# Exact scores with queries on partitions and DMA-turned exponents, in a transformer block on eight cores

## The chip, the cores and the metric

The kernel runs on all 8 cores of one Trainium2 chip. Each core computes 256 tokens (a half of one sequence of 512) and needs the keys and values of its whole sequence; no core talks to another. The metric is the device time in microseconds of the slowest core. Engines: PE is TensorE (matrix products), PEld its weight loads, DVE VectorE, ACT ScalarE, POOL GpSimd, SP the engine that here only issues DMAs.

## The reference, cut to what matters

```python
x = x + _layernorm(_L0_attn_ref(_layernorm(x), ...))      # x: 4 x 512 x 128
x = x + _layernorm(_L0_ffn_ref(_layernorm(x), ...))
# _L0_attn_ref: D=128, H=16 heads of HD=64
q, k, v = (_ln(x, s, b) @ W + bias  for q, k and v)       # each 128 -> 1024, split in 16 heads
scores = jnp.einsum('bhqd,bhkd->bhqk', q, k) / SMAX       # SMAX = sqrt(128)
p = jax.nn.softmax(scores + mask, axis=-1)                # mask: -999 at (first query, last key) only
att = jnp.einsum('bhqk,bhkd->bhqd', p, v)
h = att @ Wo + bo + x
m = gelu(_ln(h) @ W1 + b1) @ W2 + b2;  return m + h
# _L0_ffn_ref: silu(x w1) * (x w2), two 512x512 layers with gelu, then w3
```

The weights of q and k are eight times the usual size, so the scores are large and the maximum of each query must be subtracted before the exponent.

## The kernel before

The tokens are normalised, turned (features on partitions) and multiplied by the weights. The heads go in 8 pairs; `A_B` are the two heads of a pair, which lie on partitions 0 to 63 and 64 to 127 of the pair's keys and queries. To be exact enough, keys, queries and exponents are held as a high half (rounded) and a low half (what is left): `kh`/`kl`, `qh`/`ql`, `phi`/`plo`. High halves come from ACT, low ones from DVE or POOL. A product then takes three matmuls: high x high, low x high, high x low.

A pair before the change needs two kinds of scores. `scores(j, t)` multiplies high halves only, with 128 queries on partitions and 512 keys in a row (L296); DVE takes each query's maximum of it (`maxima`, L818), PE turns the maxima into a row (`turn_maxima`, L308), DVE adds a constant (`shift_rows`, L825). `shifted(j, g)` then makes the exact scores with keys on partitions: `shifts` (L322) starts the sum with the negated maxima, L336 adds the three products. ACT takes the exponent (`exp`, L622, 128x1024) and its f16 high half (L630), POOL the low half (L738; DVE does the last ones, L857 and L905). With keys on partitions, the exponents can be used at once as weights of `values(j, h)` (L358 to L360, 24 matmuls a head), whose last column sums them. DVE divides (`normalise`, L830 and L834), PE turns the result (L388), DVE applies the value scale and bias (`attention_out`, L840), and `project` (L399) multiplies it by Wo. `values_hi` (L637, ACT) and `values_lo` (L846, DVE) split the eight value tiles ahead of the loop. In spare places DVE runs `low_halves` (L853), which looks at the weights of the last block, and ACT rounds those weights (L643).

Each engine runs its own list in the order written; the lists meet in counting semaphores. PE's loop takes, in step i: keys(i+2), scores(i+1, 0), shifted(i, 0), scores(i+1, 1), shifted(i, 1), queries(i+2), values(i-1). PSUM has 8 banks of 128x512; the table of banks is the constants `ST`, `SC`, `KQ`, `PV`: 0 to 3 exact scores, 4 and 5 rough scores, 6 keys and queries, 7 the attention product.

Of the kernel before, what the change touches and what calls it, by code (L numbers as in the profile page):

```python
# [42 lines left out]
P_SHIFT = 4 * math.log(2.0) * ROOT  # L43
# [46 lines left out]

def build(nc, a, out):
    with ExitStack() as stack:
# [3 lines left out]
        def sem(name):  # L96
# [7 lines left out]
        ident_r = tensor("ident_r", [P, P], F32R)  # L104
# [10 lines left out]
        k_row = tensor("k_row", [P, S], F32R)  # L115
        base = tensor("base", [P, OWN_TOKENS])
# [21 lines left out]
        neg = [tensor(f"neg{u}", [P, QT, P], F32R) for u in range(2)]  # L138
        shift = [tensor(f"shift{u}", [P, OWN_TOKENS], F32R) for u in range(2)]
        p32 = [tensor(f"p32_{g}", [P, 2, 2, OWN_TOKENS]) for g in GROUPS]  # L140
        phi, plo = ([tensor(f"{n}{u}", [P, 2, 2, 2, OWN_TOKENS], F16) for u in range(2)] for n in ("phi", "plo"))
# [12 lines left out]
        f32, sg = (w[:].rearrange("p h t n -> p (h t) n") for w in p32)  # L154
# [11 lines left out]
                 "half_set ident_set constants_set neg_zeroed v_asked v_rooted z_made z_turned zk_made zq_made zkh_made zqh_made "  # L166
                 "zkl_made zql_made zv_made wkh_made wqh_made wkl_made wql_made ones_set bound_parts bound_out v_scales_set "
                 "v_out v_hi v_lo k_out q_out kh_made kl_made qh_made ql_made "
                 "sc_out max_twice max_made max_turned shift_made st_out exp_made phi_made phi_dve plo_pool plo_dve pv_out recip_made norm_made att_turned att_made "
# [3 lines left out]
        s = {n: sem(n) for n in names}  # L173
        asked, rooted = ({k: sem(f"{n}_{k}") for k in NORMS} for n in ("asked", "rooted"))
# [11 lines left out]
        def queries_at(j):  # L186

            return ps[:, PV if j < 2 else KQ, 0:OWN_TOKENS]

        def value_bank(n):  # L190
            return n % ST_BANKS if n < LAST_TILE else PV

        def pv_at(j):

            return ps[:, PV if j < LAST else SC, 0:PV_END].rearrange("p (h t w) -> p h t w", h=2, w=V1)

        STEPS = range(PAIRS + 1)
# [16 lines left out]
        with nc.Block() as block:  # L214
            @block.sync
            def _(sp):
# [5 lines left out]
                for g in range(FFN_GROUPS):  # L222
                    sp.dma_start(wf[:, g, :], a["wf"][:, g, :]).then_inc(s["ffn_in"], 16)
                sp.dma_start(wo[:], a["wo"]).then_inc(s["wo_in"], 16)
                sp.dma_start(w1m[:], a["w1m"]).then_inc(s["mlp_in"], 16)
                sp.dma_start(w2m[:], a["w2m"]).then_inc(s["mlp_in"], 16)
                sp.wait_ge(s["res_made"], 1)
# [4 lines left out]
            def _(pe):  # L232
# [5 lines left out]
                def keys(j):  # L238
                    if j == 0:
                        pe.wait_ge(s["wk_in"], 16)  # L240
                        pe.wait_ge(s["zk_made"], 1)
                        pe.matmul(ps[:, KQ, :], wk[:, tile(0)], zk[:], start=True, stop=True).then_inc(s["k_out"], 1)
                        return
# [3 lines left out]
                    pe.wait_ge(s["ql_made"], j)  # L247
                    w = tile(j)
                    split_product(ps[:, KQ, :], ((wkh[:, w], zkh[:]), (wkl[:, w], zkh[:]), (wkh[:, w], zkl[:])))\
                        .then_inc(s["k_out"], 1)  # L250

                def queries(j):
# [7 lines left out]
                    pe.wait_ge(s["ql_made"], j)  # L260
                    if j >= 2:
                        pe.wait_ge(s["kl_made"], j + 1)
                    w = tile(j)
# [3 lines left out]
                def value_tile(n):  # L267

                    if n == LAST_TILE:
                        pe.wait_ge(s["ql_made"], 2)  # L270

# [3 lines left out]
                    if ST_BANKS <= n < LAST_TILE:  # L275
                        pe.wait_ge(s["v_lo"], n - ST_BANKS + 1)
# [779 lines left out]
```

## Time and profile before

| | us |
|---|---|
| time, median of 3 runs | 114.1 (112.53 to 114.4) |
| the profiled execution, whole | 113.75 |
| its span, first to last instruction, slowest core | 111.8 |
| busy on it: PE, DVE, ACT, POOL | 94.5, 81.1, 67.6, 50.4 |

The page shows one execution on the slowest core: the busy time of each engine, and the chain of work followed back from the last instruction. A timeline gives the start and length of each instruction in us from the span's start; a group gives the count of a kind, its busy sum and the mean of one in ns, and after a second bar the idle time before it with what ended that. Instructions of an engine overlap by a little, so that the distance between two starts is less than the first one's length.

### The profile page before, as it was taken

What the parts mean: (1) busy time and instruction counts of PE and PEld (TensorE: products, weight loads), DVE (VectorE), ACT (ScalarE), POOL (GpSimd) and SP (SyncE); (2) the same over time, 40 slices, a digit from 0 to 9 for tenths busy, and PEclk for the clock granted to TensorE, in tenths of its full rate; (3) what the DMA queues carried; (4) which work ended last, traced back from release to release, by engine and by line L of the source; (5) the groups of instructions that cost most, each with busy time, mean ns of one, the idle gap of its engine ahead of it and who ended that gap; (6) DMA issues with size and microseconds to landing.
All of it is one profiled execution on the core that took longest, in us unless ns stands there. A gap on an engine that the chain in (4) does not pass through costs nothing.

```text
span 111.8 us, 2509 instructions; the slowest of 8 cores (109.7 to 111.8 us)
## 1 busy us (share of the span) xinstructions
PE 94.5 (85%) x1004; PEld 73.2 (65%) x1004; DVE 81.1 (73%) x174; ACT 67.6 (60%) x95; POOL 50.4 (45%) x48
## 2 busy tenths in 40 slices
PE   0498995998796799999999999988999979899920
PEld 0496433546556669787887888887838429789810
DVE  0555579659839979797988999888365663956962
ACT  4037873353986839689695959899106934842400
POOL 3147892000494563939577685270032222623520
PEclk9999999589999999999999999999999999999995
DMA  2999999810000000000000000000000000000001
GB/s 67 287 299 159 326 368 289 215 63 6 0 0 0 3 6 0 6 0 3 6 0 0 6 0 0 6 0 0 6 0 0 0 0 0 0 6 0 3 6 47
DMA packets 3180, 6.10 MB, mean 55 GB/s; under 512 B 352, under 2 KB 1120, under 8 KB 3168
## 3 DMA queue, kind: packets, MB, share of 16 engines
q1 hardware_dynamic: 2880, 5.77, 18.3%
q8 instruction: 9, 0.15, 0.5%
q10 hardware_dynamic: 288, 0.16, 0.5%
q14 instruction: 3, 0.02, 0.1%
HBM read 5.80 MB, written 0.13 MB: 53 GB/s over the span
## 4 chain that ended last, share of the span: by engine, by line
PE 52%; DVE 23%; ACT 7%; issue 6%; POOL 4%; DMA 3%; POOLq 1%; DVEq 0%; ACTq 0%
PE ps L336 9%; PE ps L412 5%; PE ps L235 5%; DVE neg L818 4%; PE ps L296 4%; PE ps L277 4%; DVE val L846 3%; DMA given<-in_given 3%; PE ps L322 3%; PE ps L358 3%; PE ps L359 2%; PE ps L360 2%; PE ps L505 2%; PE ps L511 2%; POOL plo L738 2%
## 5 line engine op out<-in xcount | busy, mean ns | idle before, releaser
L738 POOL TENSOR_TENSOR plo<-p,phi 128x1024 f16<-128x1024 f32 x14 | 30.0, 2142 | 27.4 <-ACT phi L630 25.2
L818 DVE TENSOR_REDUCE neg<-ps 128x2 fp32r<-128x1024 f32 x16 | 19.6, 1224 | 2.5 <-PE ps L299 2.4
L622 ACT ACTIVATE p<-ps 128x1024 f32<-128x1024 f32 x16 | 16.2, 1020 | 8.1 <-PE ps L336 8.1
L630 ACT ACTIVATE phi<-p 128x1024 f16<-128x1024 f32 x15 | 15.9, 1057 | 1.1
L358 PE MATMUL ps<-val,phi 128*128 128x65 f16 x112 | 11.7, 193 | 0.1
L359 PE MATMUL ps<-val,phi 128*128 128x64 f16 x112 | 11.7, 194 | 0.0
L360 PE MATMUL ps<-val,plo 128*128 128x65 f16 x112 | 11.6, 192 | 0.0
L358 PEld LDWEIGHTS ps<-val,phi 128*128 128x128 f16 x112 | 10.3, 96 | 0.7 <-issue 0.3
L359 PEld LDWEIGHTS ps<-val,phi 128*128 128x128 f16 x112 | 10.3, 97 | 0.1
L360 PEld LDWEIGHTS ps<-val,plo 128*128 128x128 f16 x112 | 10.3, 99 | 0.0
L336 PE MATMUL ps<-qh,kh 64*128 64x256 f32 x64 | 9.9, 304 | 0.0
L412 PE MATMUL ps<-given 128*128 128x128 f32 x31 | 6.0, 365 | 4.3 <-DMA given<-in_given 4.3
L846 DVE SCALAR_TENSOR_TENSOR val<-ps,v_scales,val 128x512 f16<-128x512 f32 x8 | 5.9, 748 | 5.0 <-ACT val L637 4.9
L277 PE MATMUL ps<-wv,zv 128*128 128x512 f32 x16 | 9.5, 704 | 0.0
L296 PE MATMUL ps<-kh,qh 64*128 64x512 f32 x32 | 7.9, 489 | 1.7 <-DVE neg L818 1.4
L336 PE MATMUL ps<-qh,kl 64*128 64x256 f32 x64 | 9.1, 278 | 0.0
L336 PE MATMUL ps<-ql,kh 64*128 64x256 f32 x64 | 9.0, 277 | 0.0
L637 ACT ACTIVATE val<-ps,v_scales 128x512 f16<-128x512 f32 x8 | 5.4, 686 | 4.8 <-PE ps L277 4.5
L412 PEld LDWEIGHTS ps<-given 128*128 128x128 f32 x31 | 5.3, 194 | 4.3 <-DMA given<-in_given 4.3
L296 PEld LDWEIGHTS ps<-kh,qh 64*128 64x128 f32 x32 | 3.0, 183 | 6.7 <-DVE neg L818 3.4
L853 DVE TENSOR_REDUCE low_max<-wf 128x1 f32<-128x512 uint16 (+1 forms) x9 | 7.2, 797 | 0.0
L416 PE MATMUL ps<-phi 128*128 128x512 f16 x31 | 7.0, 379 | 0.0
(170 smaller groups left out, 240.1 us busy)
## 6 DMA issues: line engine op xcount, KB each, us to landing
wf<-in_wf SPq DMA_DIRECT2D x11, 256.0 KB, 10.0
wqk<-in_wk SPq DMA_DIRECT2D x1, 512.0 KB, 5.8
wqk<-in_wq SPq DMA_DIRECT2D x1, 512.0 KB, 7.1
wv<-in_wv SPq DMA_DIRECT2D x1, 512.0 KB, 8.0
wo<-in_wo SPq DMA_DIRECT2D x1, 512.0 KB, 13.1
x<-in_x SPq DMA_DIRECT2D x1, 256.0 KB, 3.4
rows<-in_rows SPq DMA_DIRECT2D x1, 192.0 KB, 9.0
w1m<-in_w1m SPq DMA_DIRECT2D x1, 128.0 KB, 12.3
```

The source lines that it names most:

```text
L277: pe.matmul(ps[:, value_bank(n), :], zv[:, tile(n // 2)], wv[:, n % 2 * 512:n % 2 * 512 + 512], start=True, stop=True).then_inc(s["v_out"], 1)
L296: ins = pe.matmul(ps[:, SC + h, :], qh[u][HALF[h], tile(t)], kh[u][HALF[h], :], start=True, stop=t > 0)
L336: ins = pe.matmul(ps[:, ST + 2 * g + h, t * OWN_TOKENS:(t + 1) * OWN_TOKENS], w[HALF[h], at], m[HALF[h], :], start=False, stop=(t, n) == ( ...
L358: pe.matmul(dst, ph, v[:, 0:V1], start=t == 0, stop=False)
L359: pe.matmul(dst[:, 0:HD], ph, v[:, V_LO:VW], start=False, stop=False)
L360: ins = pe.matmul(dst, pl, v[:, 0:V1], start=False, stop=t == KT - 1)
L412: pe.transpose(ps[:, WARM, 0:P], ident[:], ident[:])
L622: act.activation(p32[g][:].rearrange("p h t n -> p (h t n)"), ps[:, ST + 2 * g:ST + 2 * g + 2, :].rearrange("p b n -> p (b n)"), ACT.Exp, ...
L630: act.activation(phi[j % 2][:, g].rearrange("p h t n -> p (h t n)"), p32[g][:].rearrange("p h t n -> p (h t n)"), ACT.Copy).then_inc(s["ph ...
L738: pool.tensor_tensor(plo[j % 2][:, g], p32[g][:], phi[j % 2][:, g], ALU.subtract).then_inc(s["plo_pool"], 1)
L818: dve.tensor_reduce(neg[j % 2][:, t, :].rearrange("p (h w) -> p h w", h=2)[:, :, 0], ps[:, SC:SC + 2, :], AX, ALU.max, negate=True).then_i ...
L846: dve.scalar_tensor_tensor(at[:, :, V_LO:VW], ps[:, value_bank(n), :].rearrange("p (g w) -> p g w", w=HD), v_scales[:, 0:1], at[:, :, 0:HD ...
```

## The change

The scores are made once, exactly, with queries on partitions, one tile of 128 queries at a time (`scores(n)`, n = 0 to 15, tile n is half of pair n // 2). 1/sqrt(128) goes into the queries' scale and bias. DVE takes the negated maximum of the exact scores (`maxima(n)`), adds a constant (`powers(n)`), and ACT uses it as the bias of the exponent, which is now two activations of 128x512, since each head has its own bias. The high half in f16 is made by ACT for even tiles, by DVE for odd ones; POOL makes the low half (DVE the last). The exponents now have queries on partitions, so each half (128x1024 f16, 256 KB) is turned in 128x128 blocks by a DMA transpose from SP's queue into `turned`, four tiles deep (`LANES`). `attention_out` moves from DVE to ACT. Banks, order of lists, and the place of the weight loads in SP's queue change too. Removed are `turn_maxima`, `shifts`, `shift_rows`, `maxima_again` and the constants that they used.

```diff
+LANES = 4
+P_BUFFERS = 3
+K_BANK, V_BANK = 6, 7
+def score_bank(n):
+    return (4, 2)[n % 2] if n < 4 else (0, 4, 2)[(n - 4) % 3]
+def query_bank(j):
+    return 3 if j == 0 else K_BANK if j < 3 else V_BANK
 # SP
+                def turn_halves(n):
+                    u = n % LANES
+                    if n >= LANES:
+                        sp.wait_ge(s["pv_out"], (n - LANES) // 2 + 1)
+                    sp.wait_ge(s["phi_dve" if n % 2 else "phi_act"], n // 2 + 1)
+                    sp.dma_start_transpose(turned[u][:, 0], halves[u][:, 0].rearrange("p h k -> p (h k)")).then_inc(p_turned[u], 16)
+                    if n < TILES - 1:
+                        sp.wait_ge(s["plo_pool"], n + 1)
+                    else:
+                        sp.wait_ge(s["plo_dve"], 1)
+                    sp.dma_start_transpose(turned[u][:, 1], halves[u][:, 1].rearrange("p h k -> p (h k)")).then_inc(p_turned[u], 16)
+                ffn_weights(range(0, 5))
+                turn_halves(0)
+                ffn_weights(range(5, 8))
+                turn_halves(1)
+                ffn_weights(range(8, FFN_GROUPS))
+                turn_halves(2)
 # PE, queries(j)
-                    pe.wait_ge(s["ql_made"], j)
-                    if j >= 2:
+                    if query_bank(j) == K_BANK:
                         pe.wait_ge(s["kl_made"], j + 1)
+                    elif j == 3:
+                        pe.wait_ge(s["v_lo"], VALUE_TILES)
+                    else:
+                        pe.wait_ge(s["norm_made"], j - 3)
+                        pe.wait_ge(s["ql_made"], j)
 # PE, scores(n)
+                    if score_before(n) is not None:
+                        pe.wait_ge(s["exp_made"], score_before(n) + 1)
+                    bank = score_bank(n)
+                    for m, (w, k) in enumerate(((qh[u], kh[u]), (ql[u], kh[u]), (qh[u], kl[u]))):
+                        for h in A_B:
+                            ins = pe.matmul(ps[:, bank + h, :], w[HALF[h], tile(t)], k[HALF[h], :], start=m == 0,
+                                            stop=m == 2 and t > 0)
 # PE, values(j)
+                        pe.wait_ge(s["norm_made"], j)
+                    if j + 3 < PAIRS:
+                        pe.wait_ge(s["ql_made"], j + 4)
+                    for q in range(QT):
+                        n = QT * j + q
+                        both_made(pe, n)
+                        hi, lo = (turned[n % LANES][:, w] for w in range(2))
 # PE, the loop and the end
+                for i in range(2, PAIRS):
+                    scores(2 * i)
+                    if i + 1 < PAIRS:
+                        keys(i + 1)
+                    scores(2 * i + 1)
+                    if i + 1 < PAIRS:
+                        queries(i + 1)
+                    values(i - 2)
+                    if i >= 3:
+                        turn_att(i - 3)
 # ACT
+                def exp(n):
+                    act.wait_ge(s["power_made"], n + 1)
+                    if n >= P_BUFFERS:
+                        act.wait_ge(s["plo_pool"], n - P_BUFFERS + 1)
+                    for h in A_B:
+                        ins = act.activation(p32[n % P_BUFFERS][:, h, :], ps[:, score_bank(n) + h, :], ACT.Exp,
+                                             bias=power[:, n, h:h + 1])
+                    ins.then_inc(s["exp_made"], 1)
 # DVE
+                def powers(n):
+                    dve.wait_ge(s["max_made"], n + 1)
+                    dve.tensor_scalar(power[:, n, :], neg[:, n, :], P_UP, None, ALU.add).then_inc(s["power_made"], 1)
+                def probabilities_hi(n):
+                    dve.wait_ge(s["exp_made"], n + 1)
+                    if n >= LANES:
+                        both_made(dve, n - LANES)
+                    dve.tensor_copy(halves[n % LANES][:, 0], p32[n % P_BUFFERS][:]).then_inc(s["phi_dve"], 1)
```

In the rows below, "waits" names the semaphores that an instruction waits for. On DVE, this is one step of the pair loop before (the step from the maxima of a pair to the next): `neg` are the maxima, `kl` and `ql` the low halves of keys and queries, `shift` the shift rows, `wqk` attention_out, `rz` and `att` normalise.

```order
L818 TENSOR_REDUCE neg<-ps 128x2 [waits sc_out]
L802 SCALAR_TENSOR_TENSOR kl<-ps,given,kh 128x512 [waits kh_made]
L818 TENSOR_REDUCE neg<-ps 128x2 [waits sc_out]
L814 COPY neg<-neg 128x4 [waits max_made]
L853 TENSOR_REDUCE low_max<-wf 128x1 [waits ffn_in]
L807 SCALAR_TENSOR_TENSOR ql<-ps,given,qh 128x256 [waits qh_made]
L825 TENSOR_TENSOR shift<-ps,base 128x256 [waits st_out,max_turned]
L840 TENSOR_SCALAR wqk<-ps,v_scales,given 128x256 [waits att_turned]
L830 RECIPROCAL rz<-ps 128x4 [waits pv_out]
```

And this is the step on DVE of the changed kernel: `halves` is the f16 high half of an odd tile, `power` the bias of the exponent.

```order
L797 TENSOR_REDUCE neg<-ps 128x2 [waits sc_out]
L807 CAST halves<-p_2 128x1024 [waits p_turned1,exp_made]
L801 TENSOR_SCALAR power<-neg 128x2 [waits max_made]
L786 SCALAR_TENSOR_TENSOR kl<-ps,given,kh 128x512 [waits kh_made]
L797 TENSOR_REDUCE neg<-ps 128x2 [waits sc_out]
L791 SCALAR_TENSOR_TENSOR ql<-ps,q_bias,qh 128x256 [waits qh_made]
L801 TENSOR_SCALAR power<-neg 128x2 [waits max_made]
L812 RECIPROCAL rz<-ps 128x4 [waits pv_out]
L816 TENSOR_TENSOR att<-ps,rz 128x2x2x64 [waits recip_made]
L830 TENSOR_REDUCE low_max<-wf 128x1 [waits ffn_in]
```

The shift row, the doubled maxima and attention_out are gone; a cast of 128x1024 and two `power` are new; queries_lo now stands after the second maxima, with one `power` between it and the reciprocal.

On PE, at the end of a loop step before: the queries of a later pair, then the attention product of an earlier one.

```order
L235 MATMUL ps<-zqh,wqh 128x256 [waits ql_made,kl_made,zql_made,wql_made]
L235 MATMUL ps<-zqh,wql 128x256
L235 MATMUL ps<-zql,wqh 128x256
L358 MATMUL ps<-val,phi 128x65 [waits norm_made,plo_pool]
L359 MATMUL ps<-val,phi 128x64
L360 MATMUL ps<-val,plo 128x65
```

And at the same place of the changed kernel, from the second scores tile of a step on:

```order
L338 MATMUL ps<-kh,qh 128x512 [waits exp_made]
L338 MATMUL ps<-kh,qh 128x512
L338 MATMUL ps<-kh,ql 128x512 x2
L338 MATMUL ps<-kl,qh 128x512 x2
L273 MATMUL ps<-zqh,wqh 128x256 [waits norm_made,ql_made,zql_made,wql_made]
L273 MATMUL ps<-zqh,wql 128x256
L273 MATMUL ps<-zql,wqh 128x256
L362 MATMUL ps<-val,turned 128x65 [waits p_turned2,ql_made,norm_made]
L363 MATMUL ps<-val,turned 128x64
L364 MATMUL ps<-val,turned 128x65
```

The attention product now waits for a turned tile (`p_turned`) in place of POOL's low half, and for the low half of the queries (`ql_made`) that stand just before it.

## Rows read from the trace of the kernel before

**Rows 1.** The page: busy us, share, instructions; the chain by engine.
```profile
PE 94.5 (85%) x1004; PEld 73.2 (65%) x1004; DVE 81.1 (73%) x174; ACT 67.6 (60%) x95; POOL 50.4 (45%) x48
...
PE 52%; DVE 23%; ACT 7%; issue 6%; POOL 4%; DMA 3%; POOLq 1%; DVEq 0%; ACTq 0%
```

**Rows 2.** Stretches: length, busy PE, PEld, DVE, ACT, POOL, clock, DMA, GB/s.
```profile
17.50:25.50 8.00, 6.66 (x20) 3.28 (x19) 5.60 (x10) 3.65 (x6) 0.05 (x1) 0.79 0.65 167
...
57.75:64.00 6.25, 6.25 (x96) 5.05 (x95) 5.58 (x11) 4.98 (x7) 4.28 (x3) 1.00 0.01 3
```

**Rows 3.** Timeline of DVE over one loop step: start, length, instruction.
```profile
57.83 0.17 DVE L830 RECIPROCAL rz<-ps 128x4 f32<-128x4 f32 x1
...
59.01 1.23 DVE L818 TENSOR_REDUCE neg<-ps 128x2 fp32r<-128x1024 f32 x1 [0.54 <-PE ps L299]
60.15 0.74 DVE L802 SCALAR_TENSOR_TENSOR kl<-ps,given,kh 128x512 fp32r<-128x512 f32 x1
60.83 1.23 DVE L818 TENSOR_REDUCE neg<-ps 128x2 fp32r<-128x1024 f32 x1
...
62.17 0.68 DVE L853 TENSOR_REDUCE low_max<-wf 128x1 f32<-128x512 uint16 x1
62.91 0.48 DVE L807 SCALAR_TENSOR_TENSOR ql<-ps,given,qh 128x256 fp32r<-128x256 f32 x1
...
64.09 0.17 DVE L830 RECIPROCAL rz<-ps 128x4 f32<-128x4 f32 x1
```

**Rows 4.** The chain in order of time: start, length, what.
```profile
45.98 0.43 PE ps L296 x2
...
49.51 0.04 PE ps L358
...
50.26 0.25 PE ps L308 x2
...
78.87 1.80 PE ps L399 x16
```

**Rows 5.** Timeline where POOL's subtraction meets DVE's work.
```profile
35.50 2.13 POOL L738 TENSOR_TENSOR plo<-p,phi 128x1024 f16<-128x1024 f32 x1 [1.40 <-ACT phi L630]
36.24 1.42 DVE L814 CAST neg<-neg 128x4 fp32r<-128x4 f32 x1
...
70.48 1.22 DVE L857 TENSOR_TENSOR plo<-p,phi 128x1024 f16<-128x1024 f32 x1 [0.20 <-ACT phi L630]
...
72.81 2.13 POOL L738 TENSOR_TENSOR plo<-p,phi 128x1024 f16<-128x1024 f32 x1 [2.21 <-DVE phi L905]
...
74.28 1.76 DVE L857 TENSOR_TENSOR plo<-p,phi 128x1024 f16<-128x1024 f32 x1
```

**Rows 6.** Groups by line and form: count, busy us, mean ns, idle before.
```profile
L630 ACT ACTIVATE phi<-p 128x1024 f16<-128x1024 f32 x15 | 15.9, 1057 | 1.1
L643 ACT ACTIVATE wfh<-wf 128x512 fp32r<-128x512 f32 x11 | 5.9, 613 | 0.0
...
L905 DVE CAST phi<-p 128x1024 f16<-128x1024 f32 x1 | 0.7, 693 | 0.3 <-ACT p L622 0.3
...
L929 DVE TENSOR_SCALAR trv_h<-tmv_h 128x2 f32<-128x2 f32 x1 | 0.2, 169 | 0.0
```

**Rows 7.** Timeline of the fill, ahead of the loop.
```profile
13.59 0.16 DVE L865 RECIPROCAL v_scales<-v_scales 128x1 f32<-128x1 f32 x1
...
16.82 0.74 POOL L731 TENSOR_TENSOR zql<-zq,zqh 128x256 fp32r<-128x256 f32 x1
```

**Rows 8.** DMA: GB/s in 40 slices; a queue's packets, MB, share; us to landing.
```profile
GB/s 67 287 299 159 326 368 289 215 63 6 0 0 0 3 6 0 6 0 3 6 0 0 6 0 0 6 0 0 6 0 0 0 0 0 0 6 0 3 6 47
...
q10 hardware_dynamic: 288, 0.16, 0.5%
...
x<-in_x SPq DMA_DIRECT2D x1, 256.0 KB, 3.4
...
out<-res SPq DMA_DIRECT2D x1, 64.0 KB, 1.6
```

More of the change, by code:

```diff
@@ L173, in build @@
         s = {n: sem(n) for n in names}
+        p_turned = [sem(f"p_turned{u}") for u in range(LANES)]
         asked, rooted = ({k: sem(f"{n}_{k}") for k in NORMS} for n in ("asked", "rooted"))
@@ L479, in _ @@
+                values(PAIRS - 2)
+                project(range(4, 5))
+                turn_att(PAIRS - 2)
+                project(range(5, 6))
+                values(PAIRS - 1)
+                project(range(6, 7))
+                turn_att(PAIRS - 1)
+                project(range(7, PAIRS)).then_inc(s["h_out"], 1)
                 keep_warm(NORM_PRODUCTS)
@@ L866, in _ @@
                 dve.wait_ge(s["v_scales_set"], 1)
-                dve.wait_ge(s["neg_zeroed"], 2)
                 values_lo(0)
-                maxima(0, 0)
+                maxima(0)
                 values_lo(1)
+                powers(0)
+                maxima(1)
+                keys_lo(1)
+                powers(1)
                 values_lo(2)
-                maxima(0, 1)
-                maxima_again(0)
+                queries_lo(1)
                 values_lo(3)
-                keys_lo(1)
@@ L919, in _ @@
-                attention_out(LAST)
+                keys_lo(2)
+                values_lo(5)
+                maxima(3)
+                values_lo(6)
+                powers(3)
+                queries_lo(2)
+                values_lo(7)
+                for i in range(2, PAIRS):
+                    maxima(2 * i)
+                    probabilities_hi(2 * i - 1)
+                    powers(2 * i)
+                    if i + 1 < PAIRS:
+                        keys_lo(i + 1)
+                    maxima(2 * i + 1)
+                    if i + 1 < PAIRS:
+                        queries_lo(i + 1)
+                    powers(2 * i + 1)
+                    normalise(i - 2)
+                    if i >= 3:
+                        low_halves(i - 3)
@@ new lines, in _ @@
+                last = TILES - 1
+                probabilities_hi(last)
+                dve.wait_ge(s["phi_dve"], last // 2 + 1)
+                dve.tensor_tensor(halves[last % LANES][:, 1], p32[last % P_BUFFERS][:], halves[last % LANES][:, 0], ALU.subtract)\
+                    .then_inc(s["plo_dve"], 1)
+                low_halves(5)
+                normalise(PAIRS - 2)
+                dve.wait_ge(s["rows_in"], 16)
+                for t in range(QT):
+                    ins = dve.tensor_scalar(xb[:, t, :], x[:, t, :], mv[:, t, 0:1], ry[:, KT + t:KT + t + 1],
+                                            ALU.subtract, ALU.mult)
@@ L921, in norm @@
+                done(ins)
+                dve.tensor_tensor(xb[:], xb[:], row("bo").unsqueeze(1).to_broadcast([P, QT, D]), ALU.add).then_inc(s["xb_made"], 1)
+                low_halves(6)
+                normalise(PAIRS - 1)
+                low_halves(7)
                 def norm(k, src, dst, plus=None, centred=None, meanwhile=None, made=None):
```

428 lines of the change are left out of this document (139 added, 289 removed).

## The prediction, made before the changed kernel ran

> **What bounds the kernel now.** I read the page's busy shares first: PE 85%, DVE 73%, ACT 60%, POOL 45%, and a chain that ended last of which PE holds 52% and DVE 23% [rows 1]. Those are averages, so next the stretches: in one regular step of the pair loop (57.75 to 64.00 us) PE is busy for all 6.25 us, DVE for 5.58, ACT for 4.98, POOL for 4.28, at granted clock 1.00 [rows 2]. The same step on DVE runs from one reciprocal at 57.83 to the next at 64.09: 6.26 us a pair [rows 3]. So PE sets the pace of the loop and DVE is 0.7 us behind it. In the chain the last projection ends at 78.87 + 1.80 = 80.67 [rows 4]. Everything behind that point (norms, MLP, gated block) is untouched by the change but for buffer names, so I forecast only where 80.67 goes. The sum is made against the profiled execution, 113.75 us (span 111.8 and 1.95 around it), 0.35 below the median 114.1.
>
> **What the change takes off PE.** Per pair: the rough score product (4 matmuls), 8 shift matmuls and 2 turns of maxima, 0.9 (twice a piece like 45.98's), some 0.45 and 0.25 us of a 6.25 us step [rows 4]. The exact scores keep their columns (24 products of 256 become 12 of 512) and so their 1.5 us. PE falls to about 4.5 us a pair and is no bound any more. Taken from it, this alone is worth nothing beyond DVE's 5.6.
>
> **DVE, start to start.** Away go shift rows (0.4), the doubled maxima (0.1) and attention_out (0.45, moved to ACT). In come two `powers` of 128x2, at 0.17 like the 128x2 add of L929, and one f16 copy of 128x1024, at 0.69 like L905 [rows 6]. Kept: two maxima at 1.14 (59.01 to 60.15), keys_lo 0.68 (60.15 to 60.83), queries_lo 0.40, normalise 0.63, low halves 0.62. Sum 2.28 + 0.68 + 0.40 + 0.63 + 0.62 + 0.30 + 0.65 = 5.56 us [rows 3, 6]. No gain, no loss: DVE's load stays.
>
> **A copy on DVE waits for POOL.** A cast of four numbers took 1.42 us at 36.24, and ended at 37.66, as POOL's subtraction (35.50 + 2.13 = 37.63) did. DVE's own subtraction at 74.28 took 1.76 beside POOL's of 72.81 to 74.94, against 1.22 elsewhere [rows 5]. So such an operation starts only when POOL's has ended. The Trainium skill says the same (SBUF — State Buffer, "Two separate sides"): the shared pair of ports is an exclusive lock held for a whole instruction; the trace agrees, by the two rows above. By that rule `powers` takes the lock also; no row has a `tensor_scalar` beside POOL, the cast of four numbers is the nearest, so I let it wait (bounds: 0 and 2.13). In the step this ties hi copy (0.65), `powers` (0.15), both exponents on ACT (2 x 0.61 at L643's 613 ns), queries_hi 0.4, ACT's copy 1.06, POOL's 2.13, then the next hi copy: 5.95 with handovers [rows 5, 6]. That is under the old 6.25.
>
> **The new wait that I think decides.** In PSUM the query product of pair i+1 and the attention product of pair i-2 now share bank 7. So `values(i-2)` waits for `queries_lo(i+1)`. On DVE only `powers` (0.15) stands between queries_lo(i+1) and `normalise(i-2)`, which needs the whole of values(i-2). One head of it takes 50.26 - 49.51 = 0.75 us, both 1.5 [rows 4]. Step from the hi copy at 0: copy to 0.65, powers 0.8, keys_lo 1.5, maxima 2.65, queries_lo done at 3.1, PE 3.2 to 4.75, normalise 4.8 to 5.45, low halves 6.07, maxima 7.2. Queued behind the waiting reciprocal are the low halves and the next tile's maxima, and for those wait `powers`, ACT's exponents and every later copy. POOL's second subtraction (3.6 to 5.75) then ends inside the step, so the lock costs nothing. A step is 7.2 us, 6.6 where it has no low halves (i = 2); step 7 makes no queries, so five steps have the wait: 6.6 + 4 x 7.2 = 35.4 us.
>
> **The fill.** The scales stand at 13.59 + 0.16 = 13.75 as now. Maxima(0) ends at 16.4; powers(0) waits for POOL's zql, 16.82 + 0.74 = 17.56 [rows 7]; exp(0) to 19.1; ACT goes through a value half and keys_hi(1) to 20.3; keys_lo(1), powers(1) to 21.2; ACT hi(0), a value half, exp(1) to 23.1, queries_hi(1) 23.5; queries_lo(1) 24.0; PE has idled and runs scores(2) in 1.5 us, to 25.6; maxima(2), hi(1), powers(2) to 27.55; exp(2), keys_hi(2), a value half, hi(2), another half, to 31.7; powers(3) behind POOL's lo(2) to 33.5; exp(3), queries_hi(2), the last value half to 35.7, its low half 36.4; scores(4) 37.2; maxima(4) 38.3. That is the start of step 2. With the prices above the start of step 7 is 38.3 + 35.4 = 73.7.
>
> **The end.** From 73.7: hi(13), powers(14) 0.8; maxima(15) 2.0; powers(15) waits for POOL's lo(13) to 3.2; exp(15) 4.55; hi(15) waits for lo(14), 5.5 to 6.2; lo(15) on DVE 1.22 as alone at L857's cheaper run, 7.5; its transpose; half of values(7) 0.85; normalise 0.65; turn 0.45; attention_out 0.54; project 0.35. The transpose's landing time has no row. 64 KB out of SBUF took 1.6 us, 256 KB in from HBM 3.4 us at the start [rows 8]; I take 2.3, nearer the former since both its sides are SBUF and nothing else runs, and keep 1.6 and 3.4. Sum 12.85 (12.1 to 14.0). End of the projection: 73.7 + 12.85 = 86.55, against 80.67: +5.9. 113.75 + 5.9 = 119.6 us.
>
> **The transposes' own pace.** There are 32 of 256 KB on SP's queue, four a pair, each waiting in order for the one ahead and for its own copy. From step 2 on, 26 are left between 39 and 83.6, so they hide up to 44.6 / 26 = 1.7 us each. Lower bound: 256 KB at the strip's best 368 GB/s, 0.71 us. Upper: 1,024 runs of 256 B at the 31 ns that queue 10's 288 packets took (0.5% of 16 x 111.8 us, by 288), over 16 engines: 2.0 us [rows 8]. I take 1.2, nearer the plain transfer, since it is the row of the same size. The weight loads put between the first transposes (six after the first) are asked for only by DVE in step 3, near 50 us. The SP queue's waits for pv_out are a pair older than what it sends.
>
> **Rivals.** (a) *The transposes set the pace.* At 2.0 us each the last lands at 39 + 52 = 91.0, the projection ends 2.95 later at 94, +13.3: 127. For it: the number of short runs; against it: the plain rate. It decides from 1.7 us. The Trainium skill has both: DMA: Bandwidth & Descriptors, "Latency and other measured facts", states 261 GB/s for a transpose, an estimate of 1.0 us, hidden; VectorE: DVE Perf Modes, "The three transpose paths", 1309 ns for one 128x128 block against 390 on TensorE, which taken eight times in a row would be an estimate of 10.5 us each and a time of over 300 us. No run here shows either yet. I read 1309 ns as a latency and give 22% to the whole of (a). (b) *No change.* If values(i-2) is ready in time (queries_lo early, or PE quicker than its 1.5), steps are 5.95: 38.3 + 29.75 + 12.85 = 80.9, +0.2: 114.0. Against it stands one operation of 0.15 us as cover. 13%. (c) *Faster.* The same, and besides no lock on `powers`: steps are DVE's 5.6, fill 1.5 shorter, end 2.0 shorter: 36.8 + 28 + 10.85 = 75.65, -5.0: 108.7. It decides when both the bank wait is under 0.3 us and `powers` runs beside POOL. 8%. (d) The clock: between 17.5 and 25.5, after gaps of PE, 0.79 was granted [rows 2]; PE will idle 3 us before values(7), and the short products behind the projection could run at 1.2 GHz, up to +3. It widens the range only.
>
> **Numbers.** My forecast has 57%, with its own range 116.5 to 122 (fill 1.5 either way, landing -0.7 to +1.1, clock). Measurement tells 2% from no change. Faster is (c), 0.08; within 2% is (b) and a sliver, 0.14; the rest 0.78. The range reaches to (b) below and to (a)'s bound above: 114.5 to 127.
>
> **What the profile will show.** Right: DVE idle some 1.5 us before each reciprocal of steps 2 to 6, released by PE's values; a step near 7.2; PE busy under 75% in the loop. Lock: casts of some 0.7 us stretched where POOL runs. Wrong: reciprocals that don't wait; PE's first attention product waiting for DMA instead of queries_lo, which is (a); a landing over 3.4 us.

## The result, and the profile after

| | before | after |
|---|---|---|
| time, us, median of 10 runs each | 113.66 (112.53 to 114.43) | 127.81 (127.47 to 130.37) |
| profiled execution, whole; its span | 113.75; 111.8 | 126.29; 124.4 |
| busy PE, DVE, ACT, POOL | 94.5, 81.1, 67.6, 50.4 | 91.0, 78.1, 66.9, 50.4 |

The change makes the kernel 12.6% slower: ratio 1.1255, 95% interval 1.1202 to 1.1308. Forecast were 119.6 us and a range of 114.5 to 127.0. The sign was right, the rise of 14.2 us is 2.4 times the forecast 5.9. Some executions are disturbed, whatever the kernel, on one chip so many that the median of the kernel before is 117 to 118 there; the ratios leave them out, so that a ratio below is not always the quotient of two medians.

The page of the changed kernel (busy us, share, instructions; then the chain by engine) answers to [rows 1]:

```profile
PE 91.0 (73%) x796; PEld 65.5 (53%) x796; DVE 78.1 (63%) x174; ACT 66.9 (54%) x112; POOL 50.4 (41%) x42
...
PE 42%; DVE 21%; issue 14%; ACT 9%; DMA 8%; POOL 2%; SPq 1%; POOLq 1%; DVEq 0%; ACTq 0%
```

No engine does more than before and none is near full: the time went into waits. In the chain "issue" rose from 6% to 14%, time in which PE waited for nothing that the profile can name. The stretches on the slowest core, cut at the copies of the odd tiles' high halves (length, then busy PE, PEld, DVE, ACT, POOL, then clock, DMA share, GB/s), are steps 2 to 6 and then the end up to the last projection:

```profile
39.10:46.70 7.60, 6.32 (x73) 4.37 (x74) 4.95 (x11) 4.70 (x8) 4.27 (x2) 0.86 0.55 115
46.70:53.70 7.00, 5.08 (x74) 3.71 (x72) 5.29 (x11) 4.97 (x9) 4.27 (x2) 1.00 1.08 121
53.70:60.72 7.02, 5.11 (x74) 3.73 (x72) 5.30 (x12) 4.99 (x9) 4.27 (x2) 1.00 0.99 187
60.72:68.75 8.03, 6.12 (x70) 4.40 (x66) 5.35 (x11) 4.70 (x8) 4.26 (x2) 0.79 1.00 137
68.75:77.42 8.67, 7.01 (x89) 5.44 (x89) 5.45 (x11) 4.94 (x8) 4.26 (x2) 0.80 0.79 108
77.42:93.20 15.78, 11.18 (x177) 10.22 (x174) 10.70 (x20) 9.52 (x16) 4.25 (x2) 0.89 0.65 126
```

Against [rows 2], PE is busy for 5.1 us of a 7.0 us step in place of 6.25 of 6.25. Steps 2 to 6 sum to 38.32 us (forecast 35.4). Step 2 starts at 39.10 (forecast 38.3), the end takes 15.8 (forecast 12.85). The excess is +0.8, +2.9 and +2.95, together 6.65, which is what the profiled execution's 126.29 us is above the forecast 119.6. The median is another 1.5 us higher; no sum is made here for that rest.

One regular step on DVE answers to [rows 3] (start, length, instruction, idle before and its releaser):

```profile
46.70 0.68 DVE L807 CAST halves<-p 128x1024 f16<-128x1024 f32 x1
47.30 0.16 DVE L801 TENSOR_SCALAR power<-neg 128x2 f32<-128x2 f32 x1
...
49.16 0.48 DVE L791 SCALAR_TENSOR_TENSOR ql<-ps,q_bias,qh 128x256 fp32r<-128x256 f32 x1
49.56 0.16 DVE L801 TENSOR_SCALAR power<-neg 128x2 f32<-128x2 f32 x1
51.39 0.18 DVE L812 RECIPROCAL rz<-ps 128x4 f32<-128x4 f32 x1 [1.67 <-PE ps L364]
...
53.70 0.68 DVE L807 CAST halves<-p 128x1024 f16<-128x1024 f32 x1
```

and PE's first attention product of the same step:

```profile
49.74 0.19 PE L362 MATMUL ps<-val,turned 128*128 128x65 f16 x1 [1.92 <-issue]
```

queries_lo ends at 49.16 + 0.48 = 49.64, PE starts 0.1 us later after 1.92 us of idling, and the reciprocal waits 1.67 us for the whole product. That is the bank wait as forecast. Over the kernel that reciprocal waits 13.1 us, of which 3.2 fall behind the loop:

```profile
DVE rz L812 <- PE ps L364: 13.1, 7, 2.9
```

The DMA transposes, by the page (us to landing) and by SP's timeline of the end:

```profile
q1 hardware_dynamic: 36672, 14.16, 59.0%
...
turned<-halves SPq DMA_TRANSPOSE x32, 3.3
```

```profile
81.65 1.25 SPq L248 DMA_TRANSPOSE turned<-halves  x1
82.95 1.31 SPq L253 DMA_TRANSPOSE turned<-halves  x1
84.35 1.26 SPq L248 DMA_TRANSPOSE turned<-halves  x1
85.66 1.30 SPq L253 DMA_TRANSPOSE turned<-halves  x1
```

One takes 3.3 us to land where I had 2.3, and SP is held 1.2 to 1.3 us to issue it, a cost that I had not counted at all. Before, this queue held 2,880 packets and 18.3% of the engines' time; 0.590 x 16 x 124.4 - 0.183 x 16 x 111.8 = 847 engine-us, over 32 transposes and 16 engines 1.65 us each. As the shares above go beyond 1 (1.08), the times of packets overlap, so this is an upper estimate of what a transpose takes from the others.

### The profile page after: what moved, and what is told of

Read it like the earlier page. It is cut to its first block, busy times and chain, and to the rows that moved or that the text cites. A ratio compares the mean times of both kernels' runs of the same rounds, so it can differ in the third digit from the quotient of the medians.

```text
span 124.4 us, 2122 instructions; the slowest of 8 cores (122.2 to 124.4 us)
## 1 busy us (share of the span) xinstructions
PE 91.0 (73%) x796; PEld 65.5 (53%) x796; DVE 78.1 (63%) x174; ACT 66.9 (54%) x112; POOL 50.4 (41%) x42
## 4 chain that ended last, share of the span: by engine, by line
PE 42%; DVE 21%; issue 14%; ACT 9%; DMA 8%; POOL 2%; SPq 1%; POOLq 1%; DVEq 0%; ACTq 0%
PE ps L338 11%; DMA wv<-in_wv 8%; PE ps L273 7%; ACT p L600 5%; DVE neg L797 4%; PE ps L362 4%; PE ps L383 3%; PE ps L363 3%; PE ps L364 3%; DVE val L823 3%; PE ps L373 2%; PE ps L483 2%; PE ps L489 2%; DVE kl L786 2%; DVE p L950 2%
## 5 line engine op out<-in xcount | busy, mean ns | idle before, releaser
L724 POOL TENSOR_TENSOR halves<-p,halves 128x1024 f16<-128x1024 f32 x15 | 32.0, 2131 | 33.7 <-DVE halves L807 24.3
L600 ACT ACTIVATE p<-ps,power 128x512 f32<-128x512 f32 x32 | 20.3, 688 | 10.9 <-DVE power L801 10.9
L797 DVE TENSOR_REDUCE neg<-ps 128x2 f32<-128x1024 f32 x16 | 19.5, 1218 | 4.3 <-PE ps L342 4.2
L362 PE MATMUL ps<-val,turned 128*128 128x65 f16 x128 | 13.7, 199 | 8.7 <-issue 7.4
L362 PEld LDWEIGHTS ps<-val,turned 128*128 128x128 f16 x128 | 12.4, 101 | 9.9 <-issue 9.9
L364 PE MATMUL ps<-val,turned 128*128 128x65 f16 x128 | 13.7, 200 | 0.0
L363 PE MATMUL ps<-val,turned 128*128 128x64 f16 x128 | 13.7, 201 | 0.0
L364 PEld LDWEIGHTS ps<-val,turned 128*128 128x128 f16 x128 | 12.4, 103 | 0.0
L363 PEld LDWEIGHTS ps<-val,turned 128*128 128x128 f16 x128 | 12.4, 101 | 0.0
L338 PEld LDWEIGHTS ps<-kh,qh 64*128 64x128 f32 x32 | 3.4, 204 | 12.6 <-issue 11.7
L812 DVE RECIPROCAL rz<-ps 128x4 f32<-128x4 f32 x8 | 1.4, 181 | 13.1 <-PE ps L364 13.1
L608 ACT ACTIVATE halves<-p 128x1024 f16<-128x1024 f32 x8 | 8.5, 1063 | 0.1
L338 PE MATMUL ps<-kh,ql 64*128 64x512 f32 x32 | 7.4, 451 | 0.0
L338 PE MATMUL ps<-kl,qh 64*128 64x512 f32 x32 | 7.4, 449 | 0.0
L400 PE MATMUL ps<-halves 128*128 128x512 f16 x31 | 7.0, 379 | 0.0
```

Of the source, the lines that this page charges most:

```text
L338: ins = pe.matmul(ps[:, bank + h, :], w[HALF[h], tile(t)], k[HALF[h], :], start=m == 0, stop=m == 2 and t > 0)
L362: pe.matmul(dst, hi[:, h * KT + t, :], v[:, 0:V1], start=t == 0, stop=False)
L363: pe.matmul(dst[:, 0:HD], hi[:, h * KT + t, :], v[:, V_LO:VW], start=False, stop=False)
L364: ins = pe.matmul(dst, lo[:, h * KT + t, :], v[:, 0:V1], start=False, stop=t == KT - 1)
L600: ins = act.activation(p32[n % P_BUFFERS][:, h, :], ps[:, score_bank(n) + h, :], ACT.Exp, bias=power[:, n, h:h + 1])
L608: act.activation(halves[n % LANES][:, 0], p32[n % P_BUFFERS][:], ACT.Copy).then_inc(s["phi_act"], 1)
```

## The experiments

**The changed kernel again, and the bank wait undone.** The first was run as a yardstick beside three others below: 128.05 us (126.98 to 128.73), before on that chip 114.32, ratio 1.121 (1.110 to 1.131). It had this on record:

> The changed kernel itself, timed beside the next three on one chip: 126.5 to 129 us, with one or two steps of 8 to 9 us on each core and the others at 7.0.

For the second the query products return to bank 6:

```diff
-    return 3 if j == 0 else K_BANK if j < 3 else V_BANK
+    return 3 if j == 0 else K_BANK
 # values(j)
-                    if j + 3 < PAIRS:
-                        pe.wait_ge(s["ql_made"], j + 4)
 # turn_att(j)
+                    pe.wait_ge(s["ql_made"], min(j + 5, PAIRS))
```

> All queries from pair 1 on are made in bank 6, the keys' bank, so that the attention product values(i-2) no longer waits for queries_lo(i+1). Theory A (the bank wait sets the step, and the gaps it leaves on PE lower its clock): the reciprocal's wait for PE of 1.7 to 2.9 us a step goes, steps fall from 7.0 to 8.7 us to what stands next, which is the 16 DMA engines' work for four transposes, 59.0% of 16 x 124.4 us less the 18.3% of 16 x 111.8 of the plain loads, over 32 and 16: 1.65 each, 6.6 a step. Five steps 33 for 38.3 us, total 122 to 123.5 us. Theory B (the transposes set the step, the bank only shows first): values waits for the transpose as long as it waited for the queries, total 126.5 to 128.

Measured: 120.7 us (120.47 to 122.48), ratio 1.062 (1.050 to 1.075). Every core has steps of 6.2, 5.96, 6.4, 6.4, 6.4, and the loop's clock is 1.00 from its third step on. PE's waits of one such step:

```profile
63.83 0.47 PE L273 MATMUL ps<-zkh,wkh 128*128 128x512 f32 x1 [0.60 <-ACT wqk L611]
66.43 0.35 PE L273 MATMUL ps<-zqh,wqh 128*128 128x256 f32 x1 [0.77 <-DVE kl L785]
```

These 6.4 us are a ring: bank 6 now passes from keys to queries to the turned attention, and each product waits for the reader of the one ahead. The step of 5.96, ahead of which no turned attention uses the bank, has the length that the prediction gave the chain of the copy lock (5.95), but by luck. These are POOL's and DVE's rows at its end:

```profile
49.35 2.14 POOL L723 TENSOR_TENSOR halves<-p,halves 128x1024 f16<-128x1024 f32 x1 [0.79 <-ACT halves L607]
```

```profile
50.49 1.23 DVE L796 TENSOR_REDUCE neg<-ps 128x2 f32<-128x1024 f32 x1
51.63 0.68 DVE L806 CAST halves<-p 128x1024 f16<-128x1024 f32 x1
```

POOL ends at 51.49, 0.14 us before the copy, and the copy starts without idling right behind DVE's own maxima. What DVE waits for in this step is queries_hi (0.15) and the attention product (0.40), which PE starts only behind the query products, and those wait 0.97 us for keys_lo. The loop takes 6.2 + 5.96 + 3 x 6.4 = 31.4 us in place of 38.3 (36.9 on the median core), so the bank wait, with what it does to the clock, costs some 7 us, half of the rise. The forecast gave it 35.4 - 29.75 = 5.65; what the clock has in it is seen below. Of the 7 us the end gives some back: 15.9 to 18.0 by core, where the changed kernel has 15.7 to 16.0.

**Half of the transposes.** The low halves are not turned; the product takes the high half twice.

```diff
-            engine.wait_ge(p_turned[n % LANES], 32 * (n // LANES + 1))
+            engine.wait_ge(p_turned[n % LANES], 16 * (n // LANES + 1))
 # turn_halves(n)
-                    if n < TILES - 1:
-                        sp.wait_ge(s["plo_pool"], n + 1)
...
-                    sp.dma_start_transpose(turned[u][:, 1], halves[u][:, 1].rearrange("p h k -> p (h k)")).then_inc(p_turned[u], 16)
 # values(j)
-                        hi, lo = (turned[n % LANES][:, w] for w in range(2))
+                        hi, lo = (turned[n % LANES][:, 0] for w in range(2))
```

> The low halves of the exponents are not turned: the attention product uses the turned high half in their place (this part of the computation is changed, the count of matmuls is not). Two transposes a step are left. Theory A: the regular steps stay at 7.0 us and the bank wait stays; only the end is shorter, by one issue of 1.3 us and about 1 us of the low half: 124.5 to 126. Theory B: with 3.3 us of DMA work a step in place of 6.6, steps fall to about 6.0: 117 to 120 us.

Measured: 128.24 us (127.47 to 129.51), ratio 1.131 (1.102 to 1.160), as the full change. Steps stay at 7.0 and the end at 15.7: neither is set by the transposes' rate. The end did not shrink as I had expected with no low half to wait for; PE's own list ends as late (below). One of the 16 cost the engines 1.6 us again, by its queue's share (36.5% x 16 x 125.7, less the 327 of before, by 16 and 16).

**A third transpose for every tile.** The high half is turned a second time into unused memory.

```diff
+                    sp.dma_start_transpose(spare[u], halves[u][:, 0].rearrange("p h k -> p (h k)")).then_inc(p_turned[u], 16)
-            engine.wait_ge(p_turned[n % LANES], 32 * (n // LANES + 1))
+            engine.wait_ge(p_turned[n % LANES], 48 * (n // LANES + 1))
```

> Each high half is turned a second time into tensors not yet in use, six transposes a step for four. It prices a transpose where it must bind. If the 16 engines' work counts, 1.65 each: steps of 9.9 us, five steps 49.5 for 38.3, total 138 to 142 us. If only SP's issue of 1.22 us counts: 7.3 a step, 129 to 131 us. If transposes were already setting the step before (theory B): the steps grow by half, from 7.0 to 10.5, 143 us or more.

Measured: 141.42 us (141.14 to 142.03), ratio 1.248 (1.235 to 1.260). The time is as forecast, but neither the place nor the price is: most steps stay at 7.0, and the backlog falls due behind step 7, which takes 26 to 29 us. `values` runs two pairs behind, and its cover is used up only at the end. SP issues without a pause long before, one in some 1.35 us and not in 1.65 (six between 59.67 and 67.77 us on core 7), and each issue holds it 1.3 us:

```profile
85.12 1.24 SPq L249 DMA_TRANSPOSE turned<-halves  x1
86.42 1.30 SPq L250 DMA_TRANSPOSE g<-halves  x1
87.77 1.32 SPq L255 DMA_TRANSPOSE turned<-halves  x1
```

From 85 to 90 us the DMA share is 1.04 at 197 GB/s. So SP and the DMA engines are both full here, and the run does not tell which of the two sets the pace of 1.35 us.

**PE kept busy in the wait.** 14 turns of the identity into an unused part of bank 6, just before the wait for queries_lo. Twice, the second time beside the yardstick.

```diff
                     if j + 3 < PAIRS:
+                        pe.wait_ge(s["kl_made"], j + 4)
+                        for _ in range(14):
+                            pe.transpose(ps[:, K_BANK, 384:512], ident[:], ident[:])
                         pe.wait_ge(s["ql_made"], j + 4)
```

> 14 turns of the identity (128 columns each, into bank 6, whose keys have been read) stand on PE where it waits for queries_lo in steps 2 to 6. Nothing else is changed. Theory A with the clock as its second half: PE works through the gap, the granted clock stays at 1.00 in all steps, every step is 7.0 to 7.2 us, the attention products take 1.5 us and not 2.8: 123.5 to 125.5 us. If the slow steps come from the transposes: clock up, but steps 5 and 6 still at 8.0 to 8.7, 127 to 129 us.

> The same as e3_pe_filled, beside the changed kernel on one chip. If the clock costs what its traces show (steps 3 to 6 at 7.07 on every core, against one or two at 8 to 9 without the filling), it is 1 to 2.5 us under a0_after. If the filled time is only moved, within 0.5 us of it.

Measured: 127.47 us (124.3 to 129.52), ratio 1.106 (1.089 to 1.122); again 125.61 (125.32 to 126.5), ratio 1.102 (1.096 to 1.109), 2.4 us under the yardstick. Stretches of core 3 of the second:

```profile
46.00:53.07 7.07, 6.66 (x86) 5.26 (x85) 5.29 (x11) 4.98 (x8) 4.28 (x2) 1.00 0.85 154
53.07:60.14 7.07, 6.64 (x86) 5.25 (x85) 5.28 (x11) 4.98 (x8) 4.28 (x2) 1.00 0.80 155
60.14:67.20 7.06, 6.63 (x86) 5.26 (x85) 5.28 (x11) 4.98 (x8) 4.29 (x2) 1.00 0.89 149
```

Steps 3 to 6 are 7.06 to 7.10 on all eight cores, both times. The steps of 8 and more at clock 0.8 were the clock's doing: PE idles 1.9 us in each step, now and then half speed is granted (1.2 of 2.4 GHz), and the product that DVE waits for takes longer (in the changed kernel's last loop step 2.8 us, from 72.04 to 74.8, in place of 1.65). The cores are hit at different steps. Step 2 stays at 7.3 to 7.6 on five cores and at 8.0 to 8.4 on three, where 6.6 was forecast, so the clock is not all of it there.

**`powers` left out.**

```diff
 # exp(n)
-                    act.wait_ge(s["power_made"], n + 1)
+                    act.wait_ge(s["max_made"], n + 1)
-                                             bias=power[:, n, h:h + 1])
+                                             bias=neg[:, n, h:h + 1])
```

> The 16 additions of a constant on DVE are left out and ACT takes the negated maximum itself as bias; the exponents are then 16 times smaller, which the division takes out again. If such an addition waits for POOL as the casts do (0.60 us at 32.48, 0.99 at 79.34 for an operation of 0.16), the exponent of tile 3 starts 0.5 us earlier and that of tile 15 by 0.9; steps 2 to 6 keep the bank wait and gain nothing, or 0.1. In all 1.0 to 2.0 us under a0_after. If the additions cost only their 0.16: 0.5 us or less.

Measured: 125.41 us (124.98 to 126.62), ratio 1.098 (1.088 to 1.108), 2.6 under the yardstick. I had put 0.5 us on the fill; step 2 starts at 34.5 to 36.6 in place of 38.1 to 39.5. Core 6 of the yardstick, the first tile's maxima and addition on DVE and its exponent on ACT:

```profile
15.92 1.22 DVE L797 TENSOR_REDUCE neg<-ps 128x2 f32<-128x1024 f32 x1
...
17.71 0.16 DVE L801 TENSOR_SCALAR power<-neg 128x2 f32<-128x2 f32 x1
```

```profile
17.90 1.26 ACT L600 ACTIVATE p<-ps,power 128x512 f32<-128x512 f32 x2 [2.18 <-DVE power L801]
```

and the same of the kernel without `powers`:

```profile
15.67 1.21 DVE L797 TENSOR_REDUCE neg<-ps 128x2 f32<-128x1024 f32 x1
```

```profile
16.92 1.27 ACT L600 ACTIVATE p<-ps,neg 128x512 f32<-128x512 f32 x2 [1.45 <-DVE neg L797]
```

From the start of the maxima to the exponent it is 1.98 us with the addition and 1.25 without, though the addition met no lock here: it took 0.16. It stands in DVE's list behind a low half of the values (17.05 to 17.71), and the exponent had to wait for that too. Where it did wait for POOL, as on core 4 (0.54), it is 2.36 us. For tile 2 it is 1.94 and 1.26, for tile 3, with 0.60 for the addition, 2.42 and 1.25. In the fill everything hangs on one chain, and these differences add up to 2.6 us on core 6 and 3.0 on core 4, though in the loop it is only 0.07 a step. But of that the waits for POOL are 0.2 to 0.85 by core, and the larger part is the place in DVE's list. I had weighed only the wait and the 0.16; what the lock alone is worth was not run.

Some of it is given back: on five of the eight cores PE then waits at the end for the last transpose, up to 3.35 us, and the end takes 16.0 to 18.2 (15.3 on the others):

```profile
84.95 0.20 PE L362 MATMUL ps<-val,turned 128*128 128x65 f16 x1 [3.13 <-DMA turned<-halves]
```

**The end in another order.** Projections 0 to 3 ahead of the turn of pair 5, later ones between the two tiles of `values(7)`.

```diff
-                turn_att(PAIRS - 3)
                 project(range(0, 4))
+                turn_att(PAIRS - 3)
                 values(PAIRS - 2)
                 project(range(4, 5))
                 turn_att(PAIRS - 2)
+                values(PAIRS - 1, range(0, 1))
                 project(range(5, 6))
-                values(PAIRS - 1)
+                values(PAIRS - 1, range(1, 2))
```

> Only PE's order after the loop: the first four projections go ahead of turn_att(5), values(6) is no longer behind them, and values(7) is split in its two tiles with the first one earlier. In the changed kernel values(6) starts at 85.93 though its tile had landed by about 83.6, and half 1 of values(7) could start at 88.96. Theory (the end is long by PE's order): the stretch from step 7 to the end of the projection falls from 15.8 to between 14.4 and 15.2, total 0.7 to 1.3 us under a0_after. If the last transpose alone sets it: 15.8 stays.

Measured: 130.39 us (129.79 to 132.53), ratio 1.141 (1.134 to 1.147): 2.3 us slower than the yardstick, where I had expected a gain. PE was ready earlier and stood idle for the last transpose, and behind that its products run at half clock. Core 6, PE, and stretches:

```profile
89.09 0.19 PE L362 MATMUL ps<-val,turned 128*128 128x65 f16 x1 [2.71 <-DMA turned<-halves]
89.82 0.69 PE L384 MATMUL ps<-wo,wqk 128*128 128x128 f32 x4
...
92.06 1.23 PE L384 MATMUL ps<-wo,wqk 128*128 128x128 f32 x4 [0.65 <-ACT wqk L614]
```

```profile
90.00:92.00 2.00, 1.20 (x6) 0.60 (x5) 1.20 (x3) 0.56 (x1) 0.00 (x0) 0.64 0.00 0
92.00:94.00 2.00, 1.94 (x7) 1.33 (x8) 0.57 (x2) 1.49 (x3) 0.00 (x0) 0.50 0.00 0
```

The last issue there began at 84.26, so 4.8 us lie between it and the product.

**PE kept busy at the end.** Turns of the identity into a free bank: 14 before turn_att(5), 10 before values(7).

```diff
+                pe.wait_ge(s["exp_made"], TILES - 2)
+                for _ in range(14):
+                    pe.transpose(ps[:, 0, 0:P], ident[:], ident[:])
                 turn_att(PAIRS - 3)
...
                 project(range(5, 6))
+                for _ in range(10):
+                    pe.transpose(ps[:, 0, 0:P], ident[:], ident[:])
                 values(PAIRS - 1)
```

> The changed kernel, in which PE runs 14 turns of the identity in the gap before turn_att(5) and 10 more before values(7), in bank 0, which is free there. In the changed kernel PE idles 3.5 us before turn_att(5), and the 16 projection products behind it then take 3.2 us in place of 1.8, at a granted clock of 0.66. Theory A (of the stretch from step 7 to the projection's end, 15.7 us, about 1 us is this low clock, the rest is the last transposes' issue and landing and the longer chain ahead of them): those products take 1.8 us again, both tiles of values(7) still wait for the last landing less than now, the stretch is 14.6 to 15.2, the time 0.5 to 1.2 us under the changed kernel: 126.9 to 127.6 where that is 128.1. Theory B (the last landing alone ends the stretch): the products are quick, values(7) starts when it did, no gain: 128.1. Theory C (the clock costs the whole 3 us over my forecast of 12.85): stretch 13, time 125.

Measured: 131.47 us (128.68 to 132.01), without a ratio; no execution comes below the changed kernel's 127.47. What tells more is the trace. Core 7:

```profile
83.17 0.41 PE L373 MATMUL ps<-given,att 128*128 128x128 f32 x2 [2.03 <-ACT wqk L617]
83.41 1.98 PE L383 MATMUL ps<-wo,wqk 128*128 128x128 f32 x16
...
90.69 0.20 PE L362 MATMUL ps<-val,turned 128*128 128x65 f16 x1 [0.41 <-DMA turned<-halves]
```

The 16 products take 1.98 us here (3.26 in the changed kernel) and the normalise of pair 6 comes 1.5 us earlier, yet the end is 16.05 to 17.06 on every core. On core 7 and three others values(7)'s second tile waits for the last landing, 4.2 to 4.5 us after its issue (86.45 on core 7): theory B. On the other four it never waits for a transpose. On two of them the 16 products still take 3.4 and 3.5 us, and on all four the ten turns ahead of values(7), 1.25 us and more, are on PE's path themselves, so for them this run decides nothing.

**Together.** The bank and `powers` undone in one kernel, and the same with PE filled at the end; the latter again in more rounds.

> The changed kernel with the query products back in bank 6 and without the added constant (the exponents' bias is the negated maximum itself, a changed value that the softmax divides out). Alone the first gave 7.4 us, the second 2.6. Theory A (they act in different places, the loop and the fill, and add): step 2 starts near 35.7, steps of 6.4 as with the bank alone, since there bank 6 goes from keys to queries to turned attention in a ring that has no `powers` in it, projection ends near 84.5; 10 us under the changed kernel, 118. Theory B (`powers` is in the ring of the copy lock, which sets the steps once the bank wait is gone): steps of 5.8 to 6.0 too, 3 us more: 115 to 116. Theory C (with shorter steps SP's issues, 4 x 1.3 us a pair, and the landings pile up at the end): steps as in A, stretch behind step 7 of 17 to 18, time 119.5 to 121.

> The last one with PE also kept busy at the end, by the 14 and 10 turns of the identity before turn_att(5) and before values(7). Theory A (the low clock behind PE's gap costs the end about 1 us, and nothing else is in the way): 0.5 to 1.2 us under the kernel with bank and constant changed. Theory B (the last landing ends it): no difference. In both it stays slower than the kernel before, or level with it at best (0 to 4% over), because fill (35.7 against the start of the same step before) and the last transposes' issue and landing are still there.

> The kernel with the query products in bank 6, without the added constant and with PE kept busy at the end, timed in more rounds, since its ratio to the kernel before was left between 1.00 and 1.07. Theory A (what is left is the fill's end near 35 and a stretch behind step 7 of 15.7 to 18, set by the last transposes' issue and landing): the steps repeat at 5.9 and 6.4, step 7 begins near 66.5, the projection ends at 82.5 to 84.5, against 80.67 before; 2 to 4 us slower than before: 116 to 118 where before is 114, ratio 1.02 to 1.035. Theory B (the kernel before is only disturbed more): level, ratio 0.99 to 1.01.

Measured: 120.86 us, ratio 1.058 (1.036 to 1.079); 119.12, ratio 1.036 (1.002 to 1.069); in more rounds 118.73 (117.81 to 120.08), without a ratio; the kernel before had 113.91 as its lowest beside 117.81. In the first profile of the filled kernel step 2 starts at 34.7 to 37.3, steps are 5.9 to 6.8, step 7 starts at 66.1 to 68.7, and the end takes 15.7 to 17.9. In the time the two savings do not show as a sum: with both undone it is 120.86 us where the bank alone gave 120.7, and the intervals of all three ratios overlap. In the trace they act in different places and do add: the last projection ends at 82.4 to 84.6 us on the cores of the filled kernel, and at 86.5 to 87.6 with the bank alone. On its two slowest cores what stands behind the projection, which no edit touches, takes 1.3 us longer than on the others. Steps hardly fall under those with the bank alone, 5.9 and 6.4 for 5.96 and 6.4 (theory B of the first is out), and the end's share of theory C shows on some cores. No version tried beats the kernel before.

## Why the prediction missed, point by point

- **Loads fall, PE no longer the bound:** right. PE is busy 5.1 us a step (forecast 4.5), DVE 5.3 (5.56).
- **The bank wait sets the step:** right in place and mechanism, and in size for the steps with low halves: 7.0 us for 7.2 where the clock is 1.00. Step 2 was put too short: I took 0.6 off for the missing low halves, but the next maxima cannot start before PE has made its scores, for which DVE waits (0.27 us at 45.56); it is 7.6 on the slowest core and 7.3 at best with PE filled, for 6.6. The wait leads into the clock, next point.
- **The clock** was only "widens the range", and only for the end. That is the first step that failed. The loop's sum had no term for it. On the slowest core steps 5 and 6, at 0.79 and 0.80, took 8.03 and 8.67 us for the 7.0 of the steps at 1.00: 2.7 us. (Against the forecast the loop's +2.9 is +1.0 in step 2, -0.4 in steps 3 and 4 and +2.3 in steps 5 and 6.) Filling PE's idle time gave 2.4 us back. The steps at reduced clock fall on different cores at different times, and the metric takes the slowest core. [rows 2] had shown 0.79 in a stretch in which PE idled 1.3 of 8 us; I should have asked what the wait that I forecast, 1.5 us in each step, does to it.
- **The lock on `powers`:** right. `powers(3)` took 0.60 us at 32.48 and `powers(15)` 0.99 at 79.34, in place of 0.16, and they end at 33.08 and 80.33, as POOL's subtractions do (33.06 and 80.30). The Trainium skill's rule (SBUF — State Buffer, "Two separate sides") thus holds for a `tensor_scalar` of 128x2 as well. In the forecast it is in the fill's sum, which missed by 0.8 only. Rival (c) gave a fill without the lock 1.5 us; the waits seen there are 0.2 to 0.85. The 3 us are what the whole addition costs with its place in the list.
- **The end** is the second step that failed: 15.8 for 12.85, and it failed in the path. I had the end go through tile 15's transpose. In the chain that ended last on the slowest core no transpose stands behind step 7. It runs from exp(15) to attention_out(5), which ACT has behind it in its list, and on through PE's list:

```profile
80.53 1.25 ACT p L600 x2
81.78 0.47 ACT wqk L612
...
83.05 3.05 PE ps L383 x16
```

  and by PE's timeline:

```profile
82.38 0.66 PE L373 MATMUL ps<-given,att 128*128 128x128 f32 x2 [3.53 <-ACT wqk L612]
82.84 3.26 PE L383 MATMUL ps<-wo,wqk 128*128 128x128 f32 x16
```

  PE idles 3.5 us, then runs 16 products at a granted clock of 0.58, has values(6) from 85.93, and reaches values(7) at 89.01. Neither tile of it waits for a transpose, on any core of either trace of this kernel. Rival (d) had an idle of 3 us, but before values(7). The transposes come close behind: DVE's low half of tile 15 ends at 84.64, 7.2 us into step 7 (forecast 7.5), but four issues stand in a row on SP, so that the last is made only at 85.66, 1.0 us later, a cost that I had at nothing; with the usual 3.3 us, where I had 2.3, it lands at 88.96, and from 88.5 us on the DMA share is indeed 0.00. So from 84.64 to values(7) it is 4.4 us for 2.3; both tiles then follow (1.65) and not half (0.85); and the rest takes 2.55 for 2.0. The terms of my sum make 12.64, not the 12.85 that I wrote; over them it is -0.3 + 2.1 + 0.8 + 0.55 = +3.15, which gives the 15.8.

  With half of the transposes gone PE's list still ends it at 15.7; with PE's list in the new order the landing binds on all eight cores (PE waits 1.0 to 2.7 us for it), with PE filled on four. Undoing one alone gives nothing.
- **Transposes' own pace, rival (a):** it did not decide, as half of them left the steps at 7.0. How near it came depends on the price. By the queue's share one is 1.65 us, near the 1.7 from which I had it decide; by SP's rows of the kernel with a third transpose one went every 1.35 us, between my value (1.2) and my upper bound (2.0). The Trainium skill's 261 GB/s (DMA: Bandwidth & Descriptors, "Latency and other measured facts"), stated for a non-contiguous middle dimension, would be 1.0 us by estimate; 256 KB in 1.35 us is 194 GB/s, and the measurement decides. Its 1309 ns a block (VectorE: DVE Perf Modes, "The three transpose paths") is not paid eight times in a row, as I had read it: eight blocks land in 3.3 us, not 10.5.
- **No change and faster, rivals (b) and (c):** the reciprocal waits in every step, so (b) is out. With the bank wait gone one step is 5.96, by another chain than (b)'s 5.95, and the later ones 6.4 by the ring of bank 6, which I had not seen. With `powers` gone as well no step is 5.6, and (c) is out.

## What to carry to other kernels

A forecast wait on PE has two prices, its length and the slower work behind it when the clock falls; on many cores the slowest is drawn from both. For a chain through a DMA count three things apart: how long the queue's engine is held by each issue, the landing, and the issues already standing ahead. And where two paths end together, an experiment that shortens one shows nothing: look for what came second before calling a cause refuted. An operation that is taken out also takes its place in the list with it: what it stood behind is no longer waited for, and that was worth more here than its own wait.

## What the runs showed of the hardware that was not expected

- A DMA transpose from SBUF to SBUF (128x1024 f16) holds the issuing SP for 1.22 to 1.35 us, sometimes for 2 to 3, and the queue started at most one in 1.3 us. With SP busy without a pause the DMA share was about 1, so whether the issue or the engines set this pace stays open.
- The last transpose's landing has no one length. Where PE waited for it, its product began 3.3 to 5.4 us after the issue's start in the kernel without `powers` (84.95 - 79.85 = 5.1 on the core shown), in the reordered end 3.3 on two cores and 4.6 to 4.8 on six, and with PE filled at the end 4.2 to 4.5 on four. On the reordered kernel's core 6 the DMA engines are busier from 86 to 88 us than ahead of it, with fewer bytes:

```profile
84.00:86.00 2.00, 1.46 (x29) 1.26 (x29) 1.57 (x5) 1.43 (x3) 0.00 (x0) 1.00 0.95 186
86.00:88.00 2.00, 0.39 (x4) 0.19 (x2) 0.00 (x0) 0.17 (x1) 0.00 (x0) 1.00 1.53 89
```

  What delays it was not found, nor tried further.
- An idle of 1.9 us in each step brought PE to half speed in one or two steps of most cores, while the others ran at full speed with the same idle; behind the 3.5 us idle at the end the 16 products took 3.07 to 3.50 us on all eight cores of both traces of the changed kernel, and behind 2.0 us, with PE filled, 1.95 to 1.98 on four cores and 3.4 to 3.5 on two. Which steps are hit stays open.
